# A swapped second half: 64-row products of the low weights in two row groups

## The chip, the cores and the metric

The kernel runs on one core of a Trainium2 chip. The metric is the time of one execution in device microseconds (us); the median of three runs of the kernel before is 2332.14 us.

## The reference

The program is two layers over x of 32 x 128 tokens with 512 channels. The first layer and the attention of the second are not touched by the change. The last step is a mixture of experts: 32 experts of 192 inner rows, each token goes to its top 8.

```python
xg = x_pad[t_slot].reshape(E, C, H)
g = jnp.einsum('ech,ehi->eci', xg, w_gate)
u = jnp.einsum('ech,ehi->eci', xg, w_up)
y = jnp.einsum('eci,eih->ech', jax.nn.silu(g) * u, w_down).reshape(E * C, H)
out = jnp.zeros((T + 1, H), x.dtype).at[t_slot].add(w_slot[:, None] * y)
```

## The kernel before

The expert stage works through one expert after another, and within an expert through groups of 256 slots (two halves of 128). As many groups are run as the expert has tokens; the engines read the count and branch. Experts come in pairs, so that the two weight buffers `j` are constants: a loop of 15 pairs, and one pair written out behind it.

Products are made in float16 with split operands: a float32 value is a high part and a low part, and a product is high x high + high x low + low x high. `wh`/`wl` and `dh`/`dl` are the high and low parts of the gate/up weights and of the down weights; `xh`/`xl` are those of the gathered rows.

Per group TensorE (PE) does three things, in this order: `turn` (L1828) transposes the gathered rows of group g+1 into PSUM; `down` (L1831 to L1851) multiplies the inner rows of group g with the down weights; `gate_up` (L1853 to L1877) multiplies the rows of group g+1 with the gate and up weights. The 192 inner rows are 128 (`hh1` high, `hl1` low) and 64 (`I2`). The 64 lie in `hx2`: rows 0 to 63 the high part, rows 64 to 127 the low part, so that one 128-row product with `dh[:, j, 1]`, which holds the same 64 high weights twice, makes high x high and low x high at once (L1837). The product with `dl[:, j, 1]` (L1840) has the low weights in rows 0 to 63 and zeros in rows 64 to 127 (the memsets at L628 and L2045). Bank 5 of PSUM takes the first half of the group, bank 6 the second. Each half's products of `hx2` follow each other, first half first.

ScalarE casts half of the transposed rows (L1950), weighs the finished outputs (L1934), makes silu of the gate's last 64 rows, `s2` (L1957), and of the first 128, `s1` (L1960), and in the first two groups of an expert splits the high parts of the next expert's weights. VectorE (DVE) casts the other half of `xh` (L2017), makes `xl` (L2021, L2025), in an expert's first group splits `wl` (L1992) and in its second group `dl` (`split_low_down`, L1998 and L1999, for the next expert); then it waits for `s2` and gates the 64 rows in three operations (`gated`, L2008, L2009, L2012: high part, full value, their difference), and in the same way the 128 rows. GpSimd issues the gathers (L1731) and the scatter-adds (L1739). SyncE loads the next weights once `split_low_down` is done (`w_staged`).

The semaphore `hx2_ready` counts the writes of `hx2` in a group, and `down` waits for it before its first product; `y_ps` tells ScalarE that an output half is done. `gate_up` waits for both halves of `xh` (L1866 to L1869).

Of the kernel before, what the change touches and what calls it, by code (L numbers as in the profile page):

```python
# [9 lines left out]
ALU = mybir.AluOpType  # L10
# [3 lines left out]
P = 128  # L14
# [6 lines left out]
def build(nc, x, ctx_in, w, u, Wa, Wp, w_std, w_rec, Wi, bi, Wf, bf, ln_scale, gate_w, w_gate, w_up,  # L21
# [9 lines left out]
    I2 = INTER - P  # L31
# [7 lines left out]
    GROUP = 2 * P  # L39
    SLOTS = E * CAP  # L40
    COLS = SLOTS // P
    WSC = 256.0
# [6 lines left out]
    with ExitStack() as whole:  # L49
# [6 lines left out]
        ps = whole.enter_context(nc.psum_tensor("ps", [P, 8, 512], F32))  # L56
# [5 lines left out]
        wdst = sbw("wdst", [P, 2, D])  # L62
        dh = sbw("dh", [P, 2, 2, D], F16)
        dl = sbw("dl", [P, 2, 2, D], F16)
        hh1 = sbw("hh1", [P, GROUP], F16)
        hx2 = sbw("hx2", [P, GROUP], F16)
# [19 lines left out]
        with ExitStack() as ctx:  # L86
            def sb(name, shape, dt=F32):
                return ctx.enter_context(nc.sbuf_tensor(name, shape, dt))
# [145 lines left out]
            dve_step = sem("dve_step")  # L234
# [1402 lines left out]
        with ExitStack() as ctx:  # L1637
# [10 lines left out]
            s1 = sb("s1", [P, GROUP])  # L1648
            s2 = sb("s2", [I2, GROUP])
            h1 = sb("h1", [P, GROUP])  # L1650
            h2 = sb("h2", [I2, GROUP])
            y = sb("y", [P, YBUF, 2, D])
            w_staged = sem("w_staged")
            hi_ready = sem("hi_ready")
# [16 lines left out]
            hx2_ready = sem("hx2_ready")  # L1671
# [142 lines left out]
            @block2.tensor  # L1814
            def _(pe):
                n_landed = [pe.alloc_register(f"n_landed{b}") for b in range(USUAL)]
                for b in range(USUAL):
                    pe.reg_mov(n_landed[b], 0)

                def turn(b):  # L1820
                    pe.reg_add(n_landed[b], n_landed[b], 32)
                    pe.wait_ge(landed[b], pe.snap(n_landed[b], min_val=32, max_val=32 * E * NGRP))
                    for bank, signal in ((0, rows_ps_act), (1, rows_ps_dve)):
                        for n in range(2):
                            k = 2 * bank + n
                            for h in range(2):
                                c0 = n * GROUP + h * P
                                m = pe.transpose(ps[:, bank, c0:c0 + P], xg[b][:, h, k * P:(k + 1) * P], ident[:, :])  # L1828
                        m.then_inc(signal, 1)

                def down(j, b=None):  # L1831

                    pe.wait_ge(hx2_ready, 2)
                    pe.sem_inc(hx2_ready, -2)  # L1834
                    for h in range(2):
                        o, t = ps[:, 5 + h, :], slice(h * P, h * P + P)
                        m = pe.matmul(o, hx2[:, t], dh[:, j, 1, :], start=True, stop=False)  # L1837
                        if h == 0 and b is not None:
                            m.then_inc(rows_free[b], 1)
                        pe.matmul(o, hx2[:, t], dl[:, j, 1, :], start=False, stop=False)  # L1840
                    pe.wait_ge(hh1_ready, 1)
                    pe.sem_inc(hh1_ready, -1)
                    for h in range(2):
                        o, t = ps[:, 5 + h, :], slice(h * P, h * P + P)
                        pe.matmul(o, hh1[:, t], dh[:, j, 0, :], start=False, stop=False)
                        pe.matmul(o, hh1[:, t], dl[:, j, 0, :], start=False, stop=False)
                    pe.wait_ge(hl1_ready, 1)
                    pe.sem_inc(hl1_ready, -1)
                    for h in range(2):
                        o, t = ps[:, 5 + h, :], slice(h * P, h * P + P)  # L1850
                        pe.matmul(o, hl1[:, t], dh[:, j, 0, :], start=False, stop=True).then_inc(y_ps, 1)  # L1851

                def gate_up(j):  # L1853

                    def with_xh(c0, dst):
                        for k in range(KC):
                            pe.matmul(ps[:, dst, 0:GROUP], wh[:, j, k, c0:c0 + P], xh[:, k, :], start=(k == 0), stop=False)  # L1857
                            pe.matmul(ps[:, dst, 0:GROUP], wl[:, j, k, c0:c0 + P], xh[:, k, :], start=False, stop=False)  # L1858

                    def with_xl(c0, dst, signal):  # L1860
                        for k in range(KC):
                            m = pe.matmul(ps[:, dst, 0:GROUP], wh[:, j, k, c0:c0 + P], xl[:, k, :], start=False,  # L1862
                                          stop=(k == KC - 1))
                        m.then_inc(signal, 1)

                    pe.wait_ge(xh_low_k_pe, 1)  # L1866
                    pe.sem_inc(xh_low_k_pe, -1)
                    pe.wait_ge(xh_high_k_pe, 1)
                    pe.sem_inc(xh_high_k_pe, -1)  # L1869
                    with_xh(2 * P, 3)  # L1870
                    with_xh(0, 2)
                    pe.wait_ge(xl_ready, 1)
                    pe.sem_inc(xl_ready, -1)
                    with_xl(2 * P, 3, gate2_ps)
                    with_xl(0, 2, gate_ps)
                    with_xh(P, 4)
                    with_xl(P, 4, up_ps)  # L1877

                def expert(e, j, more):
                    turn(0)  # L1880
                    down(1 - j, 0)
                    pe.wait_ge(wh_ready[j], 1)
                    pe.sem_inc(wh_ready[j], -1)
                    gate_up(j)

                    def group(g, b):
                        turn(b)
                        down(j, b)
                        gate_up(j)
                    group(1, 1)  # L1890
                    n = count_of(pe, e)
                    written_out_groups(pe, n, group)

                pe.wait_ge(id_ready, 1)
                pe.sem_inc(id_ready, -1)

                pe.sem_inc(hx2_ready, 2)
                pe.sem_inc(hh1_ready, 1)
                pe.sem_inc(hl1_ready, 1)
                pairs_of_experts(pe, expert)  # L1900
                down(1)
# [84 lines left out]
            def _(dve):  # L1986
# [8 lines left out]
                def split_low_down(j):  # L1995
                    dve.wait_ge(hi_down_ready, 1)
                    dve.sem_inc(hi_down_ready, -1)
                    dve.scalar_tensor_tensor(dl[:, j, 0, :], wdst[:, 0, :], WSC, dh[:, j, 0, :], ALU.mult, ALU.subtract)  # L1998
                    dve.scalar_tensor_tensor(dl[0:I2, j, 1, :], wdst[0:I2, 1, :], WSC, dh[0:I2, j, 1, :],  # L1999
                                             ALU.mult, ALU.subtract).then_inc(dve_step, 1)  # L2000
                    dve.wait_ge(dve_step, 1)
                    dve.sem_inc(dve_step, -1)
                    dve.sem_inc(wh_ready[j], 1)
                    dve.sem_inc(w_staged, 1)
# [9 lines left out]
                def group(split=None, look=None):  # L2014
                    dve.wait_ge(rows_ps_dve, 1)
                    dve.sem_inc(rows_ps_dve, -1)  # L2016
                    dve.tensor_copy(xh[:, 2:4, :], ps[:, 1, :].rearrange("p (k t) -> p k t", k=2)).then_inc(xh_high_k_pe, 1)  # L2017
                    dve.wait_ge(xh_low_k, 1)
                    dve.sem_inc(xh_low_k, -1)
                    dve.sem_inc(xh_low_k_pe, 1)  # L2020
                    dve.tensor_tensor(xl[:, 0:2, :], ps[:, 0, :].rearrange("p (k t) -> p k t", k=2), xh[:, 0:2, :],  # L2021
                                      ALU.subtract).then_inc(dve_step, 1)
                    dve.wait_ge(dve_step, 1)
                    dve.sem_inc(dve_step, -1)
                    dve.tensor_tensor(xl[:, 2:4, :], ps[:, 1, :].rearrange("p (k t) -> p k t", k=2), xh[:, 2:4, :],  # L2025
                                      ALU.subtract).then_inc(xl_ready, 1)
                    n = look() if look is not None else None
                    if split is not None:
                        split()
                    dve.wait_ge(s2_ready, 1)  # L2030
                    dve.sem_inc(s2_ready, -1)  # L2031
                    gated(ps[I2:2 * I2, 3, 0:GROUP], s2[:, :], hx2[0:I2, :], hx2_ready, h2[:, :], hx2[I2:2 * I2, :], hx2_ready)
                    dve.wait_ge(s_ready, 1)
                    dve.sem_inc(s_ready, -1)
                    dve.wait_ge(up_ps, 1)
                    dve.sem_inc(up_ps, -1)
                    gated(ps[:, 4, 0:GROUP], s1[:, :], hh1[:, :], hh1_ready, h1[:, :], hl1[:, :], hl1_ready)
                    return n
# [3 lines left out]
                    n = group((lambda: split_low_down(1 - j)) if more else None, lambda: count_of(dve, e))  # L2042
                    written_out_groups(dve, n, lambda g, b: group())

                dve.memset(dl[I2:2 * I2, 0, 1, :], 0.0)  # L2045
                split_low(0)
                split_low_down(0)
                pairs_of_experts(dve, expert)
# [23 lines left out]
```

## Time and profile before

| | |
|---|---|
| Median of 3 runs | 2332.14 us (2328.72 to 2587.53) |
| Profiled execution | 2329.34 us, span 2327.6 us |
| PE busy | 2140.6 us (92%) |
| PE weight loads | 1619.4 us (70%) |
| DVE busy | 1601.8 us (69%) |
| ACT busy | 1137.5 us (49%) |
| POOL busy | 1474.0 us (63%) |
| Mean granted clock of PE | 0.98 |

The expert stage lasts from about 1268 us to the end of the span; the attention and routing stages lie before it. Busy time is summed over an engine's instructions; a product's recorded duration includes its way through the array, so products of a dense sequence overlap in the records, and the distance from start to start tells what one costs.

### The profile page before, as it was taken

What the parts mean: (1) busy time and instruction counts of PE and PEld (TensorE: products, weight loads), DVE (VectorE), ACT (ScalarE), POOL (GpSimd) and SP (SyncE); (2) the same over time, 40 slices, a digit from 0 to 9 for tenths busy, and PEclk for the clock granted to TensorE, in tenths of its full rate; (3) what the DMA queues carried; (4) which work ended last, traced back from release to release, by engine and by line L of the source; (5) the groups of instructions that cost most, each with busy time, mean ns of one, the idle gap of its engine ahead of it and who ended that gap; (6) DMA issues with size and microseconds to landing.
All of it is one profiled execution on the core that took longest, in us unless ns stands there. A gap on an engine that the chain in (4) does not pass through costs nothing. (4 is left out here: it accounts for less than half of the span.)

```text
span 2327.6 us, 61010 instructions
## 1 busy us (share of the span) xinstructions
PE 2140.6 (92%) x19896; PEld 1619.4 (70%) x19992; DVE 1601.8 (69%) x3233; ACT 1137.5 (49%) x2817; POOL 1474.0 (63%) x1665
## 2 busy tenths in 40 slices
PE   1899999999999999999952999999999999999997
PEld 1677777777776777777731677777777777777775
DVE  5577777777777777777632667677776667776674
ACT  1445545555545555455431455455555555554553
POOL 4125565565565655665556777777777777777775
PEclk9999999999999999999975999999999999999999
DMA  5000100100100001001101788888788888888776
GB/s 118 20 29 28 36 27 27 36 27 27 36 27 27 27 29 34 27 27 36 35 15 57 172 167 190 168 177 177 179 176 181 160 181 183 182 170 178 172 160 96
DMA packets 159050, 222.49 MB, mean 96 GB/s; under 512 B 49536, under 2 KB 83456, under 8 KB 158976
## 3 DMA queue, kind: packets, MB, share of 16 engines
q0 software_dynamic: 74752, 144.02, 31.7%
q1 hardware_dynamic: 79616, 69.24, 10.2%
q10 hardware_dynamic: 4608, 8.39, 1.0%
q8 instruction: 28, 0.46, 0.1%
q14 instruction: 46, 0.38, 0.1%
HBM read 136.34 MB, written 96.73 MB: 100 GB/s over the span
## 5 line engine op out<-in xcount | busy, mean ns | idle before, releaser
L1739 POOL DMA_INDIRECT out_dram<-y,m_add x300 | 498.8, 1663 | 173.7 <-POOLq L1747 111.2
L1857 PE MATMUL ps<-xh,wh 128*128 128x256 f16 x1752 | 398.3, 273 | 5.4 <-PEq L1869 5.3
L1858 PE MATMUL ps<-xh,wl 128*128 128x256 f16 x1752 | 398.3, 273 | 0.0
L1731 POOL DMA_INDIRECT xg<-z_scratch,slot_t x292 | 294.0, 1007 | 94.2 <-issue 71.0
L621 POOL DMA_INDIRECT slot_scratch<-pair,slots x248 | 247.6, 998 | 100.0 <-issue 42.2
L981 PEld LDWEIGHTS ps<-xnT,wqk 128*128 128x128 f32 x2048 | 238.5, 194 | 31.2 <-issue 31.2
L981 PE MATMUL ps<-xnT,wqk 128*128 128x128 f32 x2048 | 241.4, 277 | 16.1 <-PEq L1230 16.1
L1934 ACT ACTIVATE y<-ps,wts_now 128x512 f32<-128x512 f32 x294 | 185.3, 681 | 135.9 <-ACTq L1933 135.9
L1862 PE MATMUL ps<-xl,wh 128*128 128x256 f16 x1752 | 239.0, 273 | 0.0
L2008 DVE SCALAR_TENSOR_TENSOR hx<-ps,s 64x256 f16<-64x256 f32 x146 | 62.2, 426 | 220.5 <-DVEq L2031 219.5
L1857 PEld LDWEIGHTS ps<-xh,wh 128*128 128x128 f16 x1752 | 171.3, 98 | 46.8 <-issue 13.8
L1950 ACT ACTIVATE xh<-ps 128x512 f16<-128x512 f32 x146 | 87.2, 597 | 219.6 <-ACTq L1949 219.6
L1858 PEld LDWEIGHTS ps<-xh,wl 128*128 128x128 f16 x1752 | 171.3, 98 | 33.0
L1828 PE MATMUL ps<-ident,xg 128*128 128x128 f32 x1168 | 152.9, 274 | 37.8 <-DMA xg<-z_scratch,slot_t 34.7
L1862 PEld LDWEIGHTS ps<-xl,wh 128*128 128x128 f16 x1752 | 171.4, 98 | 19.8
L1828 PEld LDWEIGHTS ps<-ident,xg 128*128 128x128 f32 x1168 | 132.3, 141 | 41.7 <-DMA xg<-z_scratch,slot_t 36.1
L2009 DVE SCALAR_TENSOR_TENSOR h<-ps,s 64x256 f32<-64x256 f32 (+1 forms) x292 | 121.8, 417 | 0.0
L994 PE MATMUL ps<-wv,xnT 128*128 128x512 f32 x256 | 118.4, 605 | 0.0
L1837 PE MATMUL ps<-dh,hx 128*128 128x512 f16 x294 | 112.4, 382 | 5.3 <-PEq L1834 5.3
L2017 DVE CAST xh<-ps 128x512 f16<-128x512 f32 x146 | 100.0, 685 | 23.9 <-DVEq L2016 23.5
L2025 DVE TENSOR_TENSOR xl<-ps,xh 128x512 f16<-128x512 f32 x146 | 101.0, 692 | 21.5
L1049 PE MATMUL ps<-wp,oT 128*128 128x512 f32 x256 | 115.2, 593 | 0.0
(276 smaller groups left out, 4646.0 us busy)
## 6 DMA issues: line engine op xcount, KB each, us to landing
wst<-in_L_ffn_w_gate_dram SPq DMA_DIRECT2D x32, 384.0 KB
wst<-in_L_ffn_w_up_dram SPq DMA_DIRECT2D x32, 384.0 KB
xt<-in_x_dram SPq DMA_DIRECT2D x32, 256.0 KB, 2.6
ct<-in_ctx_dram SPq DMA_DIRECT2D x32, 256.0 KB, 2.7
out_dram<-x SPq DMA_DIRECT2D x32, 256.0 KB, 2.8
z_scratch<-zn ACTq DMA_DIRECT2D x32, 256.0 KB, 2.0
wdst<-in_L_ffn_w_down_dram SPq DMA_DIRECT2D x32, 256.0 KB
out_dram<-y,m_add POOLq DMA_INDIRECT x300, 5.1
```

What stands on the lines that cost most here:

```text
L621: pool.indirect_dma_start(out=slot_d[:, :], out_offset=bass.IndirectOffsetOnAxis(ap=slots[:, k:k + 1], axis=0), in_=pair[:, k, :], in_offs ...
L981: m = pe.matmul(ps[:, bank, c * T:(c + 1) * T], wqk[:, k, j, 4 * c:4 * c + 4, :].rearrange("p h d -> p (h d)"), xnT[:, k, :], start=(k == ...
L994: m = pe.matmul(ps[:, V_BANK, :], xnT[:, k, :], wv[:, k, :], start=(k == 0), stop=(k == KC - 1))
L1049: m = pe.matmul(ps[:, PR_BANK, :], oT[:, k, :], wp[:, k, :], start=(k == 0), stop=(k == KC - 1))
L1731: pool.indirect_dma_start(out=xg[b][:, h, :], out_offset=None, in_=z_d[:, :], in_offset=bass.IndirectOffsetOnAxis(ap=rows(h), axis=0)).the ...
L1739: pool.indirect_dma_start(out=acc_d[:, :], out_offset=bass.IndirectOffsetOnAxis(ap=m_add[:, k, h:h + 1], axis=0), in_=y[:, k, h, :], in_of ...
L1828: m = pe.transpose(ps[:, bank, c0:c0 + P], xg[b][:, h, k * P:(k + 1) * P], ident[:, :])
L1857: pe.matmul(ps[:, dst, 0:GROUP], wh[:, j, k, c0:c0 + P], xh[:, k, :], start=(k == 0), stop=False)
L1858: pe.matmul(ps[:, dst, 0:GROUP], wl[:, j, k, c0:c0 + P], xh[:, k, :], start=False, stop=False)
L1862: m = pe.matmul(ps[:, dst, 0:GROUP], wh[:, j, k, c0:c0 + P], xl[:, k, :], start=False, stop=(k == KC - 1))
L1934: act.activation(y[:, k, h, :], ps[:, 5 + h, :], ACT.Copy, scale=wts_now[:, h:h + 1])\
L2009: dve.scalar_tensor_tensor(full, up, 1.0 / WSC, s, ALU.mult, ALU.mult).then_inc(dve_step, 1)
```

## The change

The first half of a group keeps `hx2` as it was (high part in rows 0 to 63, low part in rows 64 to 127). In the second half the two are swapped. VectorE writes each half by itself: per half a high part and a full value, then after the step semaphore the two differences, six operations of 64 x 128 in place of three of 64 x 256. `dl[:, j, 1]` holds the low weights in both row halves, so `split_low_down` writes them twice, and the memset at L2045 goes. `down` issues the two `dh` products of 128 rows first, then a 64-row product with `dl` for each half: rows 0 to 63 for the first half, rows 64 to 127 for the second, each with the rows where its high part lies. The zeros are no longer multiplied. `hx2_ready` is counted to four.

```diff
-            h2 = sb("h2", [I2, GROUP])
+            h2 = sb("h2", [P, GROUP])
...
-                    pe.wait_ge(hx2_ready, 2)
-                    pe.sem_inc(hx2_ready, -2)
+                    pe.wait_ge(hx2_ready, 4)
+                    pe.sem_inc(hx2_ready, -4)
                     for h in range(2):
                         o, t = ps[:, 5 + h, :], slice(h * P, h * P + P)
                         m = pe.matmul(o, hx2[:, t], dh[:, j, 1, :], start=True, stop=False)
                         if h == 0 and b is not None:
                             m.then_inc(rows_free[b], 1)
-                        pe.matmul(o, hx2[:, t], dl[:, j, 1, :], start=False, stop=False)
+                    for h in range(2):
+                        o, t, half = ps[:, 5 + h, :], slice(h * P, h * P + P), slice(h * I2, h * I2 + I2)
+                        pe.matmul(o, hx2[half, t], dl[half, j, 1, :], start=False, stop=False)
...
-                pe.sem_inc(hx2_ready, 2)
+                pe.sem_inc(hx2_ready, 4)
...
-                    dve.scalar_tensor_tensor(dl[0:I2, j, 1, :], wdst[0:I2, 1, :], WSC, dh[0:I2, j, 1, :],
+                    dve.scalar_tensor_tensor(dl[0:I2, j, 1, :], wdst[0:I2, 1, :], WSC, dh[0:I2, j, 1, :], ALU.mult, ALU.subtract)
+                    dve.scalar_tensor_tensor(dl[I2:2 * I2, j, 1, :], wdst[0:I2, 1, :], WSC, dh[0:I2, j, 1, :],
                                              ALU.mult, ALU.subtract).then_inc(dve_step, 1)
...
-                    gated(ps[I2:2 * I2, 3, 0:GROUP], s2[:, :], hx2[0:I2, :], hx2_ready, h2[:, :], hx2[I2:2 * I2, :], hx2_ready)
+                    halves = [(slice(h * P, h * P + P), slice(h * I2, h * I2 + I2), slice(I2 - h * I2, 2 * I2 - h * I2)) for h in range(2)]
+                    for t, own, _ in halves:
+                        dve.scalar_tensor_tensor(hx2[own, t], ps[I2:2 * I2, 3, t], 1.0 / WSC, s2[:, t], ALU.mult, ALU.mult).then_inc(hx2_ready, 1)
+                        a = dve.scalar_tensor_tensor(h2[own, t], ps[I2:2 * I2, 3, t], 1.0 / WSC, s2[:, t], ALU.mult, ALU.mult)
+                    a.then_inc(dve_step, 1)
+                    dve.wait_ge(dve_step, 1)
+                    dve.sem_inc(dve_step, -1)
+                    for t, own, other in halves:
+                        dve.tensor_tensor(hx2[other, t], h2[own, t], hx2[own, t], ALU.subtract).then_inc(hx2_ready, 1)
...
-                dve.memset(dl[I2:2 * I2, 0, 1, :], 0.0)
```

## Rows read from the trace of the kernel before

**Rows 1.** Stretches of 250 us: length, each engine's busy us, PE's clock, DMA share, GB/s.

```profile
1500.00:1750.00 250.00, 249.02 (x1927) 191.14 (x1926) 176.28 (x352) 132.69 (x328) 191.90 (x143) 1.00 0.81 176
1750.00:2000.00 250.00, 246.73 (x1898) 188.62 (x1897) 174.42 (x349) 131.29 (x321) 186.84 (x141) 0.99 0.82 175
```

**Rows 2.** Timeline of PE over a group: start us, duration us, engine, line, what.

```profile
1804.43 0.38 PE L1837 MATMUL ps<-dh,hx 128*128 128x512 f16 x1
...
1810.52 1.04 PE L1828 MATMUL ps<-ident,xg 128*128 128x128 f32 x8
1811.39 0.38 PE L1837 MATMUL ps<-dh,hx 128*128 128x512 f16 x1
1811.61 0.38 PE L1840 MATMUL ps<-dl,hx 128*128 128x512 f16 x1
1811.82 0.38 PE L1837 MATMUL ps<-dh,hx 128*128 128x512 f16 x1
1812.04 0.38 PE L1840 MATMUL ps<-dl,hx 128*128 128x512 f16 x1
1812.25 0.38 PE L1845 MATMUL ps<-dh,hh 128*128 128x512 f16 x1
...
1813.55 0.27 PE L1857 MATMUL ps<-xh,wh 128*128 128x256 f16 x1
```

**Rows 3.** Groups by line: form and count, busy us, mean ns, idle before.

```profile
L2008 DVE SCALAR_TENSOR_TENSOR hx<-ps,s 64x256 f16<-64x256 f32 x146 | 62.2, 426 | 220.5 <-DVEq L2031 219.5 <-ACT s L1957 0.7
...
L1999 DVE SCALAR_TENSOR_TENSOR dl<-wdst,dh 64x512 f16<-64x512 f32 x32 | 21.7, 679 | 0.0
```

**Rows 4.** Timeline of DVE in the same group.

```profile
1809.58 0.43 DVE L2008 SCALAR_TENSOR_TENSOR hx<-ps,s 64x256 f16<-64x256 f32 x1 [2.23 <-DVEq L2031]
1809.92 0.42 DVE L2009 SCALAR_TENSOR_TENSOR h<-ps,s 64x256 f32<-64x256 f32 x1
1810.49 0.42 DVE L2012 TENSOR_TENSOR hx<-h,hx 64x256 f16<-64x256 f32 x1
...
1811.85 0.42 DVE L2012 TENSOR_TENSOR hl<-h,hh 128x256 f16<-128x256 f32 x1
1812.19 0.68 DVE L2017 CAST xh<-ps 128x512 f16<-128x512 f32 x1
```

**Rows 5.** Timeline at a boundary between two experts, DVE and PE.

```profile
1820.54 0.69 DVE L2017 CAST xh<-ps 128x512 f16<-128x512 f32 x1 [1.31 <-DVEq L2016]
...
1821.38 0.27 PE L1857 MATMUL ps<-xh,wh 128*128 128x256 f16 x1 [0.71 <-PEq L1869]
```

**Rows 6.** Waits of the expert stage: total us, times, longest us.

```profile
PEld ps L1857 <- issue: 13.8, 21, 2.0
```

**Rows 7.** Timeline of PE in the attention stage: changes to row-tiled products.

```profile
598.59 0.38 PE L999 MATMUL ps<-mask_st,identb 128*128 128x512 bf16 x1
...
598.90 1.14 PE L1076 MATMUL ps<-Rt,Lt 32*128 32x512 f32 x8
599.86 0.29 PE L1084 MATMUL ps<-qT,kT 32*128 32x128 f32 x4
...
608.57 3.60 PE L1049 MATMUL ps<-wp,oT 128*128 128x512 f32 x8
```

**Rows 8.** The change back to 128 rows: timeline, and L1067's group by form.

```profile
631.71 0.60 PE L1067 MATMUL ps<-nx,sel_r 17*128 17x128 f32 x4
632.25 0.19 PE L1130 MATMUL ps<-selb,ustrict 128*128 128x32 bf16 x1
...
L1067 PE MATMUL ps<-nx,sel_r 17*128 17x128 f32 x256 | 34.5, 275 | 0.0
```

**Rows 9.** Timeline of DVE: operations of 128 elements behind each other.

```profile
42.51 0.28 DVE L1589 TENSOR_TENSOR cm<-dm,srl 128x128 f32<-128x128 f32 x1
42.71 0.28 DVE L1590 TENSOR_TENSOR cm<-dm,srl 128x128 f32<-128x128 f32 x1
```

**Rows 10.** Timeline of DVE in a group with the down weights' split.

```profile
1786.66 0.69 DVE L1998 SCALAR_TENSOR_TENSOR dl<-wdst,dh 128x512 f16<-128x512 f32 x1 [0.19 <-DVEq L1997]
1787.27 0.68 DVE L1999 SCALAR_TENSOR_TENSOR dl<-wdst,dh 64x512 f16<-64x512 f32 x1
1788.69 0.42 DVE L2008 SCALAR_TENSOR_TENSOR hx<-ps,s 64x256 f16<-64x256 f32 x1 [0.75 <-ACT s L1957]
```

## The prediction

> **What bounds the kernel now.** I read first the busy times by stretch, to see which engine fills the expert stage, the only stage that the diff touches: in 250 us PE is busy 249 and 247 us, VectorE 176 and 174 [rows 1]. The clock there is granted at 1.00 and 0.99, so PE runs at its upper level and no clock effect is to be won.
>
> Next the timeline of PE over one steady group [rows 2]. From one group's first dh·hx2 product (L1837) on, four products of 512 columns start 0.215 us apart; the four that the diff touches take 1811.39 to 1812.25, 0.86 us, and the next gate product (L1857) starts without a hole. One group earlier L1837 starts at 1804.43, so a group lasts 6.96 us, and PE sets it. There are 146 groups (count of the first gating operation) and 32 splits of the down weights, one of them before the first group [rows 3].
>
> Then VectorE in the same group, since the diff lengthens its part [rows 4]. Its chain from the first gating operation (L2008, 1809.58) to the end of hx2's low half (L2012, 1810.49 + 0.42 = 1810.91) is 1.33 us. PE wants hx2 at 1811.39. How long PE lags behind a VectorE result it really waits for is seen at an expert's end: the cast of xh ends at 1820.54 + 0.69 = 1821.23, L1857 starts at 1821.38, 0.15 later [rows 5]. So hx2 has 1811.39 - 0.15 - 1810.91 = 0.33 us to spare, and the cast of xh (ends 1812.87, L1857 at 1813.55) 0.53 us.
>
> Last the waits: at some boundaries between experts VectorE is what ends last. There the cast comes 1.31 us late behind the branches of the loop, and PE idles 0.71 us [rows 5]; the wait list counts 21 such waits before L1857's weight load, 13.8 us together [rows 6].
>
> **The change on PE.** Ten products per group stay ten. The two dl·hx2 products become products of 64 rows in different row groups and different banks, one right behind the other. The expert stage has no such products, but the earlier stage has 32-row ones, from which I price three things.
> - Side by side: eight 32-row products of 512 columns (L1076) take 598.90 to 599.86, 0.96 us; eight 128-row ones of the same type and width (L1049) take 3.60 us, (3.60 - 0.59) / 7 = 0.43 apart, 3.4 us in a row [rows 7]. Four row groups do work together. I take the second half product as starting 0.01 us behind the first, as the four L1084 in 0.29 us suggest.
> - Into the narrow form: the last 128-row L999 starts at 598.59, L1076 at 598.90: 0.31 apart, where products of 512 columns in two-byte types otherwise follow at 0.215 [rows 2, 7]. The change of form costs 0.095 us.
> - Back: four 17-row L1067 last 0.60 together and 0.275 each, so they start 0.11 apart, the last at 632.04; the 128-row L1130 behind starts at 632.25, 0.21 later [rows 8]. Again about 0.10 us.
>
> So the sequence dh, dh, dl half, dl half, next: 0.215 + 0.31 + 0.215 + 0.10 = 0.84 us for 0.86 (the second half runs beside the first). **The gain on PE is 0.02 us a group**, because two changes of form eat the product that is saved. The bounds: without any cost of change 0.86 - 3 x 0.215 - 0.01 = 0.20 gained; without working side by side 0.84 + 0.215 - 0.86 = 0.19 lost. Of the two the first is nearer, as the pairing has a row for it.
>
> The Trainium skill, TensorEngine Tiling (Array Packing), Tiling Modes, Key Properties, says that changing the tiling mode, as against the tile, drains the engine. The 0.31 us of the trace agrees with a rule that speaks against this change; by that page's "up to 2x" for short contractions alone (its Overview) the sum would be the 0.20 us case below.
>
> **The change on VectorE.** Three operations of 64x256 become six of 64x128. Half-wide ones: two 128x128 operations last 0.28 each and start 0.20 apart [rows 9]; I take these although they read SBUF and hold 128 partitions, since 64 and 128 partitions cost the same in this trace (0.42 for L2012 on either [rows 4]). Chain: 3 x 0.20 + 0.28, then 0.15 for the step semaphore (1809.92 + 0.42 to 1810.49 [rows 4]), 0.20 + 0.28: 1.51 us against 1.33, **0.18 us later**. Bounds: 0 if starts come twice as close; if every half operation costs a whole one, 3 x 0.34 + 0.42 + 0.15 + 0.34 + 0.42 = 2.35, 1.02 later. The lower is nearer.
>
> In a steady group 0.18 lies under the 0.33 of hx2; the 128 x 256 chain, the cast and hl behind it come 0.18 later while PE comes 0.02 earlier, 0.20 under 0.53. Nothing else is queued on VectorE there that PE needs sooner. Without that cover it would cost 0.18 x 146 = 26 us.
>
> - At the 21 boundaries there is no cover: the cast that PE waits for comes 0.18 later and PE's 0.02 is not earned: 21 x 0.18 = +3.8 us.
> - The weight split writes dl's half a second time: one more 64x512 operation, 0.61 us (L1998 to L1999, start to start; it lasts 0.68) in 31 groups. The split ends 1787.95, and hx2 waits 0.75 us for ScalarE's s2 [rows 10], of which some 0.60 is usable after a 0.15 lag. Needed: 0.61 + 0.20 = 0.81, so the chain starts 0.21 late, ends 0.39 late, 0.06 over the 0.33: 31 x 0.06 = +1.9 us. The weight DMAs that SP issues after the split go out 0.6 us later; the next split of the same buffer is an expert, four to five groups, away.
> - The memset that goes lay in start-up waiting: 0. PE's products wait for four increments instead of two; the four come from the operations priced. The first product of half 1 moves ahead of the first half's dl product, with no new wait: both halves stood behind the same semaphore.
>
> **Sum:** 125 x -0.02 = -2.5; +3.8; +1.9: about +3 us. The profiled execution took 2329.34 us (span 2327.6 and 1.7 around it), 2.8 below the median shown, 2332.14. On the first scale I forecast 2332, on that of the median **2335 us**: no change that a measurement tells (2% is about what it can tell).
>
> **Rivals.**
> - *The halves pack freely* (no cost of form): 125 x -0.20 = -25, boundaries +3.8, split groups 0.61 + 0.38 - 0.60 + 0.18 - 0.33 = 0.24 x 31 = +7.4: -14, 2318 us. Speaks for it: 64-row halves are not the 32-row rows. Against: both changes of form in the trace cost the same 0.1. Chance 0.07.
> - *A full drain at each change*: the next product starts only where the record of the last ends (0.38 after its start [rows 2], not 0.31). 0.215 + 0.38 + 0.38 = 0.975 for 0.86: 146 x 0.115 = +17, 2349 us. Against: L1076 started before L999's record ended. Chance 0.08.
> - *The change doesn't do what it says on PE*: the halves run one after the other, 146 x 0.19 = +28, 2360 us. For it: no 64-row f16 pair stands in the trace. Against: L1076. Chance 0.05.
> - *The other side, slower by over 2%*: VectorE's half operations cost as whole ones. hx2 then comes 1.02 late, 0.69 over its cover, 146 x 0.69 = +101, 2433 us. It begins to cost in every group from 0.33 and passes 2% (47 us) at 0.33 + 47 / 146 = 0.65. Against: the 0.28 rows. Chance 0.03.
>
> **The numbers.** The forecast holds 0.77; by itself it spans 2327 to 2345 (a delay of 0.10 to 0.30 on VectorE). With the drain case (2349) that is 0.85; the free case and the pair in a row are left out, and 8 in 10 lie from 2322 to 2350. Only the last rival leaves the 2% (slower 0.03); all of PE's bound, 146 x 0.20 = 29 us, is 1.3%, so faster has 0.01; same 0.96.
>
> **What would show it.** In the profile after: L1837 to the first half product 0.31, second half product within 0.01, next L1845 0.30 behind; six 64x128 operations in 1.51 us; the steady group at 6.94 us; L1857's waits longer by some 4 us. A group near 6.75 would be the free case, above 7.05 one of the slow ones. I am wrong if half operations on VectorE take nearer to 0.42, or if switching between 64 and 128 rows is priced otherwise than between 32 and 128.

## The result and the profile after

| | before | after |
|---|---|---|
| median | 2330.43 us | 2377.21 us |
| ratio | | 1.0204, 95% interval 1.0192 to 1.0215 |
| profiled execution (span) | 2329.34 us (2327.6) | 2377.47 us (2375.7) |

The change makes the kernel 2.0% slower, 47 us; the forecast was 2335 us, and the range ended at 2350. That the kernel is slower is clear; whether by more than 2% the interval leaves open. One of the eight runs of the kernel before, 2587.53 us, fell into a slower state of the chip and is left out of the ratio. The first view that answers is that of the stretches, against [rows 1]:

```profile
1500.00:1750.00 250.00, 242.02 (x1840) 174.95 (x1839) 187.17 (x447) 126.84 (x310) 181.64 (x137) 1.00 0.78 170
1750.00:2000.00 250.00, 240.59 (x1828) 173.97 (x1827) 186.80 (x446) 126.82 (x309) 179.23 (x137) 1.00 0.79 169
```

PE was busy 249 and 247 us there and is now busy 242 and 241, at the same clock; VectorE went from 176 and 174 to 187. So PE waits more, and VectorE has more to do. The timeline of PE, first in a group behind a split of the down weights, then in a steady group up to the start of the next, against [rows 2]:

```profile
1811.09 1.04 PE L1828 MATMUL ps<-ident,xg 128*128 128x128 f32 x8
1812.79 0.59 PE L1837 MATMUL ps<-dh,hx 128*128 128x512 f16 x2 [0.66 <-PEq L1834]
...
1818.87 1.04 PE L1828 MATMUL ps<-ident,xg 128*128 128x128 f32 x8
1819.85 0.59 PE L1837 MATMUL ps<-dh,hx 128*128 128x512 f16 x2
1820.37 0.39 PE L1842 MATMUL ps<-dl,hx 64*128 64x512 f16 x2
1820.69 0.39 PE L1847 MATMUL ps<-dh,hh 128*128 128x512 f16 x1
...
1825.93 1.04 PE L1828 MATMUL ps<-ident,xg 128*128 128x128 f32 x8
```

The four products themselves take 1819.85 to 1820.69, 0.84 us, as forecast. But the steady group lasts 1818.87 to 1825.93, 7.06 us for 6.96: from the transposes to L1837 it is 0.98 us, where [rows 2] have 1811.39 - 1810.52 = 0.87. Behind the split it is 1812.79 - 1811.09 = 1.70, 0.83 more. The same two groups on VectorE, against [rows 4, 10]:

```profile
1809.05 0.68 DVE L2001 SCALAR_TENSOR_TENSOR dl<-wdst,dh 64x512 f16<-64x512 f32 x1
1809.74 0.69 DVE L2002 SCALAR_TENSOR_TENSOR dl<-wdst,dh 64x512 f16<-64x512 f32 x1
1810.87 0.29 DVE L2037 SCALAR_TENSOR_TENSOR hx<-ps,s 64x128 f16<-64x128 f32 x1 [0.44 <-DVEq L2034]
...
1812.04 0.61 DVE L2043 TENSOR_TENSOR hx<-h,hx 64x128 f16<-64x128 f32 x2
...
1817.93 0.29 DVE L2037 SCALAR_TENSOR_TENSOR hx<-ps,s 64x128 f16<-64x128 f32 x1 [1.89 <-DVEq L2034]
1818.14 0.29 DVE L2038 SCALAR_TENSOR_TENSOR h<-ps,s 64x128 f32<-64x128 f32 x1
1818.45 0.29 DVE L2037 SCALAR_TENSOR_TENSOR hx<-ps,s 64x128 f16<-64x128 f32 x1
1818.66 0.29 DVE L2038 SCALAR_TENSOR_TENSOR h<-ps,s 64x128 f32<-64x128 f32 x1
1819.09 0.60 DVE L2043 TENSOR_TENSOR hx<-h,hx 64x128 f16<-64x128 f32 x2
1819.73 0.42 DVE L2011 SCALAR_TENSOR_TENSOR hh<-ps,s 128x256 f16<-128x256 f32 x1
```

The chain lasts 1817.93 to 1819.09 + 0.60, 1.76 us, not 1.51. Its starts lie 0.21 apart inside a half, but 0.31 from the first half to the second, and the two differences are 0.60 - 0.29 = 0.31 apart. hx2 is complete at 1819.69; L1837 starts 0.16 later. So hx2 ends last, and PE waits for it. It does in nearly every group: in 140 of the 146 L1837 starts within 0.2 us of the end of the chain, in the kernel before in 5.

The waits before a weight load (total us, times, longest), of the kernel before and then after, show where it adds up. The second line after, for the gate products, answers [rows 6].

```profile
PEld ps L1837 <- issue: 7.0, 7, 2.8
```

```profile
PEld ps L1837 <- issue: 40.5, 61, 3.5
...
PEld ps L1859 <- issue: 24.1, 29, 3.1
```

Before the down products 33.5 us are added, before the gate products 10.3: 44 of the 48 us between the two spans. The same list has two new lines, 63.1 us before L1842 and 34.7 before L1847, at the two changes of form; e1 below has them too (62.9 and 34.2) and is no slower, so they are not the loss.

Which groups lose the time is seen from the starts of PE's transposes (L1828). The table sums the steps from one group's first transpose to the next one's by the group whose down products lie in the step:

| down products of | steps | before, us | after, us | more, us |
|---|---|---|---|---|
| an expert's first group | 31 | 219.7 | 226.1 | 6.4 |
| its second group, behind the split of the down weights | 31 | 222.6 | 248.1 | 25.5 |
| its last group, then the next expert's gate products | 30 | 219.4 | 229.7 | 10.3 |
| every other group | 52 | 367.1 | 372.2 | 5.1 |

Over half of the loss lies in the groups behind the split, where the longer chain and the longer split meet.

### The profile page after: what moved, and what is told of

The parts are those of the page before. It is cut to its first block and busy times, and to the rows that moved or that the text cites. A ratio compares the mean times of both kernels' runs of the same rounds, so it can differ in the third digit from the quotient of the medians.

```text
span 2375.7 us, 61479 instructions
## 1 busy us (share of the span) xinstructions
PE 2160.2 (91%) x19896; PEld 1588.3 (67%) x19992; DVE 1681.3 (71%) x3702; ACT 1141.3 (48%) x2817; POOL 1467.6 (62%) x1665
## 5 line engine op out<-in xcount | busy, mean ns | idle before, releaser
L1859 PE MATMUL ps<-xh,wh 128*128 128x256 f16 x1752 | 399.4, 273 | 12.5 <-PEq L1871 12.5
L1731 POOL DMA_INDIRECT xg<-z_scratch,slot_t x292 | 289.1, 990 | 94.7 <-issue 68.6
L2037 DVE SCALAR_TENSOR_TENSOR hx<-ps,s 64x128 f16<-64x128 f32 x292 | 85.9, 294 | 185.8 <-DVEq L2034 182.9
L1828 PE MATMUL ps<-ident,xg 128*128 128x128 f32 x1168 | 152.6, 274 | 37.5 <-DMA xg<-z_scratch,slot_t 33.2
L1828 PEld LDWEIGHTS ps<-ident,xg 128*128 128x128 f32 x1168 | 132.4, 141 | 40.8 <-DMA xg<-z_scratch,slot_t 34.1
L1847 PE MATMUL ps<-dh,hh 128*128 128x512 f16 x294 | 114.5, 389 | 0.0
L1837 PE MATMUL ps<-dh,hx 128*128 128x512 f16 x294 | 88.0, 380 | 27.8 <-PEq L1834 27.2
```

The source lines that it names most:

```text
L1731: pool.indirect_dma_start(out=xg[b][:, h, :], out_offset=None, in_=z_d[:, :], in_offset=bass.IndirectOffsetOnAxis(ap=rows(h), axis=0)).the ...
```

## Experiments

Theory A: the loss is VectorE's, hx2 late by 0.44 instead of 0.18 us, and the longer split behind the same cover; PE's part is neutral. Rival B: the changes of form on PE cost more than their rows show. Rivals C to H are set against single steps. To put numbers to A, I replayed the groups of the trace before one by one, with each group's own cover (the time by which hx2 is ready before PE wants it), a later chain and a longer split. The delays put in were read from the trace after, so this is an estimate that accounts for the loss and not a forecast; what it gives for single steps stands in their expectations.

| run | what is changed | median | ratio, 95% interval |
|---|---|---|---|
| e1 | PE alone | 2330.8 | 0.9995 (0.9985 to 1.0006) |
| e2 | six half operations, not swapped | 2340.0 | 1.0042 (1.0029 to 1.0056) |
| e3 | VectorE alone | 2377.7 | 1.0197 (1.0174 to 1.0219) |
| e4 | whole change, dl written once | 2360.2 | 1.0124 (1.0102 to 1.0145) |
| e5 | 64-row pair in one row group | 2353.4 | 1.0095 (1.0079 to 1.0110) |
| e6 | dl written twice, nothing else | 2336.7 | 1.0028 (1.0018 to 1.0039) |
| e7 | whole change, copies by ScalarE and DMA | 2349.6 | 1.0089 (1.0073 to 1.0104) |
| e8 | e7 with the copy later | 2338.6 | 1.0048 (1.0034 to 1.0061) |

All ratios are to the kernel before on the same chip.

**PE alone (e1).**

```diff
                         m = pe.matmul(o, hx2[:, t], dh[:, j, 1, :], start=True, stop=False)
-                        pe.matmul(o, hx2[:, t], dl[:, j, 1, :], start=False, stop=False)
+                    for h in range(2):
+                        o, t, half = ps[:, 5 + h, :], slice(h * P, h * P + P), slice(h * I2, h * I2 + I2)
+                        pe.matmul(o, hx2[half, t], dl[half, j, 1, :], start=False, stop=False)
```

> The kernel before with the change on PE alone: two 64-row products in two row groups, hx2 and dl written as before (the second half's low weights are zeros, so 64 rows of high x low are left out there; the work on PE is the changed kernel's). Theory A, VectorE is the cause: about 1 us faster than before, 2329 us, with 0.31 us into the pair, under 0.01 between the two and 0.32 out of it. Rival B, the changes of form on PE are the cause: 30 to 47 us slower, 2360 to 2377 us.

No change can be measured. Its PE timeline has the pair as in the changed kernel:

```profile
1805.09 0.59 PE L1837 MATMUL ps<-dh,hx 128*128 128x512 f16 x2
1805.62 0.39 PE L1842 MATMUL ps<-dl,hx 64*128 64x512 f16 x2
1805.94 0.39 PE L1847 MATMUL ps<-dh,hh 128*128 128x512 f16 x1
```

Two products within 0.39 us, where one lasts 0.38, run side by side; into the pair it is 1805.62 - 1805.09 - 0.215 = 0.31, out of it 0.32. The step takes 0.85 us for 0.86. Rival B falls.

**VectorE alone (e3).** The products of before with the changed kernel's VectorE:

```diff
-                    for h in range(2):
-                        o, t, half = ps[:, 5 + h, :], slice(h * P, h * P + P), slice(h * I2, h * I2 + I2)
-                        pe.matmul(o, hx2[half, t], dl[half, j, 1, :], start=False, stop=False)
+                        pe.matmul(o, hx2[:, t], dl[:, j, 1, :], start=False, stop=False)
```

> The changed kernel with the products of before: 128 rows with dl (whose second half now holds the low weights too, so low x low is added). VectorE does all of the change, PE none of it. Theory A: as slow as the changed kernel or 1 us more, 2378 us. Rival B: near the kernel before, at most 2345 us.

2377.7 us, the whole loss. Its waits before L1837 are those of the changed kernel:

```profile
PEld ps L1837 <- issue: 39.3, 62, 3.3
```

**Half operations without the swap (e2).** Both halves' high parts go to rows 0 to 63, with the products of before; behind the new `halves` stand the six operations of the change:

```diff
-                    gated(ps[I2:2 * I2, 3, 0:GROUP], s2[:, :], hx2[0:I2, :], hx2_ready, h2[:, :], hx2[I2:2 * I2, :], hx2_ready)
+                    halves = [(slice(h * P, h * P + P), slice(0, I2), slice(I2, 2 * I2)) for h in range(2)]
+                    for t, own, _ in halves:
...
```

> The kernel before with VectorE's three 64x256 operations cut into six of 64x128, not swapped: both halves' high parts go to rows 0 to 63. Products as before. Theory A, the two extra 0.1 us of the chain come where an operation writes other partitions than the one before it: the third operation starts 0.21 us behind the second and the last 0.21 behind the fifth, the chain lasts 1.58 us, 0.25 later than before, and the replayed groups give +7 us, 2337 us. Rival C, the halves cost it (another column range, or more operations): starts of 0.30 and 0.32 as in the changed kernel, chain 1.77, +26 us, 2357 us.

```profile
1798.59 0.29 DVE L2034 SCALAR_TENSOR_TENSOR hx<-ps,s 64x128 f16<-64x128 f32 x1 [1.90 <-DVEq L2031]
1798.80 0.28 DVE L2035 SCALAR_TENSOR_TENSOR h<-ps,s 64x128 f32<-64x128 f32 x1
1799.00 0.29 DVE L2034 SCALAR_TENSOR_TENSOR hx<-ps,s 64x128 f16<-64x128 f32 x1
1799.21 0.29 DVE L2035 SCALAR_TENSOR_TENSOR h<-ps,s 64x128 f32<-64x128 f32 x1
1799.65 0.49 DVE L2040 TENSOR_TENSOR hx<-h,hx 64x128 f16<-64x128 f32 x2
1800.16 0.42 DVE L2008 SCALAR_TENSOR_TENSOR hh<-ps,s 128x256 f16<-128x256 f32 x1
```

The third operation starts 0.20 behind the second (0.31 in the changed kernel), the last 0.49 - 0.29 = 0.20 behind the fifth (0.31), and the chain lasts 1.55 us, 0.22 more than before. Number of operations and column ranges are the same in both kernels, so rival C falls: what costs 0.1 us, twice in the chain, is that the next operation lies in other partitions. The time, +9 us for +7 expected, is that of a delay that stays under the cover in steady groups, which last 6.96 us here.

**The second write of dl, taken out (e4) and by itself (e6).**

```diff
-                    dve.scalar_tensor_tensor(dl[0:I2, j, 1, :], wdst[0:I2, 1, :], WSC, dh[0:I2, j, 1, :], ALU.mult, ALU.subtract)
-                    dve.scalar_tensor_tensor(dl[I2:2 * I2, j, 1, :], wdst[0:I2, 1, :], WSC, dh[0:I2, j, 1, :],
+                    dve.scalar_tensor_tensor(dl[0:I2, j, 1, :], wdst[0:I2, 1, :], WSC, dh[0:I2, j, 1, :],
                                              ALU.mult, ALU.subtract).then_inc(dve_step, 1)
```

e6 makes the opposite edit in the kernel before.

> The changed kernel without the second write of dl in the split (its second half stays zero, so the second half's 64 rows of high x low are left out). Theory A, the split's extra 0.69 us cost 0.55 us in each of 31 groups as the chain behind it has no cover left: 2357 us, and the waits of 0.8 us before L1837 fall to about 0.25. Rival D, the split stays hidden under ScalarE's s2 as predicted (0.06 in 31 groups): 2375 us.

> The kernel before with the second write of dl alone (products of 128 rows, low x low is added). Theory A, the split's 0.69 us and the late chain share one cover: alone the split costs little, +4 us, 2334 us, though taking it from the changed kernel saves some 20. Rival F, the two add up: +20 us, 2350 us.

Out of the changed kernel the write takes 2377.2 - 2360.2 = 17 us with it; added to the kernel before it costs 6. The waits before L1837's weight load, first e4, then e6:

```profile
PEld ps L1837 <- issue: 18.1, 47, 3.2
```

```profile
PEld ps L1837 <- issue: 8.8, 15, 2.7
```

40.5 us fall to 18.1 without the write; alone it adds 1.8 to the 7.0 of before. Rivals D and F fall: chain (+29 us, e4) and split (+6, e6) cost more together (+47) than their sum, as both eat the same cover.

**The pair in one row group (e5).** Both 64-row products use rows 0 to 63, VectorE as before:

```diff
+                        o, t, half = ps[:, 5 + h, :], slice(h * P, h * P + P), slice(0, I2)
```

> The kernel before, only that both dl products have 64 rows and lie in the same row group (rows 0 to 63); VectorE as before. Theory A: the pair then runs one after the other, 0.215 + 0.31 + 0.215 + 0.32 = 1.06 us for 0.86, 0.20 in 146 groups, +29 us, 2359 us; against the pair in two row groups this is what working side by side is worth. Rival E, row groups make no difference: as the kernel with the pair in two row groups.

```profile
1800.05 1.04 PE L1828 MATMUL ps<-ident,xg 128*128 128x128 f32 x8
1800.92 0.59 PE L1837 MATMUL ps<-dh,hx 128*128 128x512 f16 x2
1801.45 0.60 PE L1842 MATMUL ps<-dl,hx 64*128 64x512 f16 x2
1801.98 0.39 PE L1847 MATMUL ps<-dh,hh 128*128 128x512 f16 x1
...
1807.22 1.04 PE L1828 MATMUL ps<-ident,xg 128*128 128x128 f32 x8
```

The pair lasts 0.60 for 0.39, the group 7.17 us for 6.96. The second row group is worth 0.21 us a group; without it the two changes of form stand bare, 1.06 us for 0.86. The time, +23 us, is below the 29 expected: where PE waits for VectorE anyway, as at the ends of experts, the 0.21 is not lost a second time. Rival E falls.

**The swap without VectorE (e7, e8).** ScalarE copies the second half's high part to rows 64 to 127 of a tile `hs`, a DMA doubles dl, VectorE's operations are those of before (the two signals for the halves of xh share one semaphore there):

```diff
+                    act.activation(hs[I2:2 * I2, :], hx2[0:I2, P:2 * P], ACT.Copy).then_inc(hx2_ready, 1)
...
+                    sp.dma_start(dl[I2:2 * I2, j, 1, :], dl[0:I2, j, 1, :]).then_inc(dl_twice, 16)
...
+                        pe.matmul(o, (hx2[half, t], hs[half, :])[h], dl[half, j, 1, :], start=False, stop=False)
```

> The whole change with VectorE left as before: ScalarE, idle after s1, copies the second half's high part (64x128) to other rows, and a DMA on SP's queue copies dl to its second half; the products are those of the changed kernel, in two row groups. Theory A: PE's 0.01 us a group is all that is left, 2329 us, 1 us faster than before and no different within 0.1%. Rival B: slower than before by over 1%.

A miss: +19 us. Steady groups last 6.96 us again, but from one expert to the next ScalarE is late:

```profile
1726.49 0.31 ACT L1972 ACTIVATE hs<-hx 64x128 f16<-64x128 f16 x1 [0.78 <-ACTq L1971]
1729.25 0.60 ACT L1959 ACTIVATE xh<-ps 128x512 f16<-128x512 f32 x1 [2.46 <-ACTq L1958]
```

The copy is now the last instruction of ScalarE's group and waits for VectorE, so the next expert's branches start behind it, and its cast of xh comes 2.46 us after the copy. The idle time itself is hardly longer than before (in the median of the experts' first groups 1.99 us for 1.88); it begins later, and the cast starts 2.21 us behind the transposes for 1.06. The loss shows in the down products of these first groups: summed as in the table above, their steps take 233.9 us for 219.7. e8 puts the copy behind that cast, in the next group, and the pair at the end of the down step:

> The kernel with the two copies, but ScalarE's copy of the high part stands behind its cast of xh in the next group instead of at the end of its own group, and the pair of 64-row products is last in the down step, so that it needs the copy latest. Theory G, the copy at the end of ScalarE's list delayed what follows at an expert's end (branches, the next cast of xh, weight split) and so the waits of 0.27 us more before the gate products and of 0.48 us before the down products: they go, and the time is that of the kernel before, 2329 to 2332 us. Rival H, the DMA that copies dl or the new waits on PE cost the 19 us: still 2345 us or more.

Half a miss: +11 us remain. PE's own idle time before the first down product is 6.0 us, after 12.5 in e7 and 5.3 in the kernel before; before the first gate product it is 6.4, after 9.9 and 5.3. That bears theory G out for this part. But the last 128-row products of the down step, which now wait for the copy too (L1857 in this kernel), wait more:

```profile
PEld ps L1857 <- issue: 16.4, 42, 1.0
```

In the kernel before these products waited 2.2 us in 5 cases. By PE's starts, this is some 5 of the 11 us; the rest stays open, and the dl copy by DMA was not tried by itself. A version of this pair that beats the kernel before was not found, and e1, where VectorE is left alone and the pair still brings nothing, says that little could be won.

## Why the prediction was wrong

- **The change on PE: right.** 0.31 into the pair, 0.32 out of it for 0.215 + 0.10, the two within 0.01; 0.84 to 0.85 us for 0.84, and e1 shows no change as a whole. e5, without the second row group, shows the price of the two changes openly. The Trainium skill, TensorEngine Tiling (Array Packing), Tiling Modes, Key Properties, says that a change of tiling mode drains the engine; the trace of this pair agrees, at 0.1 us for each of its two changes.
- **The chain on VectorE: the term that failed.** I gave every half operation a start 0.20 behind the one before and found 0.18 us; measured 0.44 (1.77 in the median of the 146 groups, for 1.33). Operations in the same partitions do start 0.20 to 0.21 apart (e2), but the two that move to other partitions start 0.31 apart, and each lasts 0.29 for 0.28. The row for it stood next to those I had read. In [rows 4] L2012 ends at 1810.91 in rows 64 to 127, and the row behind it, on all rows, starts 0.03 after that end:

```profile
1810.94 0.42 DVE L2008 SCALAR_TENSOR_TENSOR hh<-ps,s 128x256 f16<-128x256 f32 x1
```

The second L2012, on all rows, is followed 0.08 before its end. I took the first for a matter of waits; semaphore waits do stand at both places, so the row could suggest the price but not show it.
- The Trainium skill, VectorE: DVE Perf Modes, section Two Vector instructions with no wait between them, has this as a model: an instruction is held until all earlier ones have finished if an input starts in another quadrant (a group of 32 partitions) than the first input of the last instruction that read the same memory, or if its output starts in another quadrant than the last output there. By it the first operation of the second half is held by its output and the last difference by both, in the changed kernel, and neither in e2. The traces agree: starts 0.31 and 0.31, against 0.20 and 0.20; and so does the second write of dl, held by its output alone, 0.69 for 0.61.
- **What the cover is worth was right**, 0.33 us, and that is why the size mattered: 0.18 stays under it, 0.44 is 0.11 over it in a steady group, seen as 7.06 us for 6.96. The chain alone costs 29 us (e4), where the forecast had 3.8 for it at the boundaries and nothing elsewhere. The prediction's fourth rival had this wait and its threshold, for another reason: it took the price of whole operations (1.02), which is far too much, and needed 0.65 for 2% because it left the split alone. Neither sign that the prediction named for being wrong came true: the half operations last 0.29 us, not 0.42, and the changes of form cost what they had cost between 32 and 128 rows. A steady group above 7.05, named as a sign of one of the slow rivals, did come.
- **The split: mis-sized.** I took 0.61 us for the second write and 0.15 for the way from the split's end to the chain. The write takes 0.69 (1809.05 to 1809.74; again another partition range, from the same inputs), and the chain starts 0.44 behind it, with the step semaphore, two signals and the waits between. Of the 0.75 us of cover 0.31 was usable, not 0.60. In the group shown L1837 is 0.83 us late, for 0.06 forecast; e4 puts the split's share at 17 us for 1.9. The prediction's own sum, with the sizes measured, gives this number as an estimate: 0.69 for the write and 0.34 from the group before (0.44, less the 0.10 that PE has waited itself), less 0.31 of cover, starts the chain 0.72 late; with its own 0.44 it ends 1.16 late, 0.83 over the 0.33. The 0.44 could have been read before: in four of the 31 groups of the kernel before the chain starts that close behind the split, as here:

```profile
2019.52 0.68 DVE L1999 SCALAR_TENSOR_TENSOR dl<-wdst,dh 64x512 f16<-64x512 f32 x1
2020.64 0.43 DVE L2008 SCALAR_TENSOR_TENSOR hx<-ps,s 64x256 f16<-64x256 f32 x1 [0.44 <-DVEq L2031]
```

- **The boundaries: right in kind**, 0.44 instead of 0.18 in some 21 groups is 9 us; the waits before the gate products grew by 10.3.
- **The chances.** The forecast, with 0.77, rested on a delay of at most 0.30 us on VectorE, just under the cover; slower by over 2% had 0.03. The sum of the split groups did add chain and split against one cover, but no rival let both be longer at once, and that is what happened.

## What to carry to other kernels

A 64-row pair in two row groups saves one 512-column product (0.21 us) and pays for two changes of form (0.10 each): by this sum it would have to stay in the narrow form for more than one pair to gain, which no run here tried. Cutting vector operations so that they alternate between partition ranges costs about 0.1 us at each change, on top of the cost of the added operations. Where several edits lengthen the same chain, add them up against its cover once, in the group where they meet, and not one by one.

## What the runs showed that I had not expected

- The hold on VectorE: 0.31 from start to start for 0.20 when the next 128-element operation writes the other 64 partitions; 0.69 for 0.61 in the split, where the inputs lie in the same partitions and only the output moves.
- Work appended to an engine's list at the end of an expert delays all that follows on that engine: in e7 a copy of 0.31 us, for which ScalarE had time in steady groups, made its first cast for the next expert start 1.15 us later, and the kernel lost 19 us with steady groups unchanged at 6.96.
- Costs under one cover add more than linearly: +29 (chain) and +6 (split) make +47.
